# Order of ScalarE's work in a Sturm-count segment: the shifted diagonal directly behind the signs

**Profiler page.** How to read it: one execution, slowest core, us unless ns; L and a number is a source line. 1 busy time by engine, 2 the same in 40 slices (tenths; PEclk the granted TensorE clock), 3 DMA queues, 4 the chain that set the end, 5 groups by cost and what they waited for, 6 DMA issues and landing times. The chain is left out here.

```text
span 4235.4 us, 79792 instructions
## 1 busy us (share of the span) xinstructions
PE 3271.0 (77%) x24066; PEld 2417.1 (57%) x24066; DVE 3317.2 (78%) x21458; ACT 1772.3 (42%) x6701; POOL 99.7 (2%) x185
## 2 busy tenths in 40 slices
PE   5888887777787777777775877877868328999997
PEld 5777776776676666766664544434434314555554
DVE  7988988988898888988888888898889973333332
ACT  2343343333334444433333645655656202444443
POOL 0000000000000000000001000000000001100000
PEclk5555555555555555555555988998989669999999
DMA  3000000000000000000000000000000000000000
GB/s 104 2 2 2 2 2 2 2 2 2 1 2 1 1 1 2 1 1 1 2 1 1 1 1 1 1 1 1 1 1 1 1 20 0 6 6 11 5 6 10
DMA packets 15177, 22.31 MB, mean 5 GB/s; under 512 B 621, under 2 KB 10394, under 8 KB 14234
## 3 DMA queue, kind: packets, MB, share of 16 engines
q1 hardware_dynamic: 14746, 17.20, 1.3%
HBM read 10.90 MB, written 6.29 MB: 4 GB/s over the span
## 5 line engine op out<-in xcount | busy, mean ns | idle before, releaser
L1275 PE MATMUL hh_redc<-hh_rc,g_ones 128*128 128x1 f32 x1020 | 299.2, 362 | 288.8 <-DVE hh_rc L893 288.8
L1244 PEld LDWEIGHTS hh_yps<-hh_XR,g_ag 128*128 128x128 bf16 x11469 | 486.3, 114 | 60.2 <-issue 58.2
L1275 PEld LDWEIGHTS hh_redc<-hh_rc,g_ones 128*128 128x128 f32 x1020 | 255.7, 311 | 356.9 <-DVE hh_rc L893 356.9
L1244 PE MATMUL hh_yps<-hh_XR,g_ag 128*128 128x3 bf16 x11469 | 417.7, 167 | 45.9 <-issue 44.0
L1172 ACT ACTIVATE hh_ry<-hh_z,g_ident 128x1 f32<-128x1 f32 x510 | 150.2, 294 | 671.6 <-DVE hh_z L884 644.7
L1278 PE MATMUL hh_upd<-hh_ry,g_ones 128*128 128x2 f32 x1020 | 284.4, 348 | 94.7 <-DVE hh_ry L905 74.7
L616 PE MATMUL p_gate<-p_hs,g_wihT 128*128 128x256 f32 (+2 forms) x624 | 319.6, 619 | 16.2 <-DVE p_hh L473 9.1
L1278 PEld LDWEIGHTS hh_upd<-hh_ry,g_ones 128*128 128x128 f32 x1020 | 255.4, 311 | 123.0 <-issue 122.5
L532 ACT ACTIVATE p_ga<-p_gate,g_bl 128x256 f32<-128x256 f32 (+2 forms) x312 | 175.5, 564 | 333.1 <-PE p_gate L618 227.8
L1705 DVE TENSOR_TENSOR g_YT<-ew_C,ew_PR 128x56 f32<-128x56 f32 x1280 | 276.9, 216 | 41.7
L1250 PE MATMUL hh_upd<-hh_PNL,g_ident 128*128 128x2 f32 (+30 forms) x990 | 303.1, 398 | 0.0
(11 more groups left out here) (487 smaller groups left out, 7841.1 us busy)
## 6 DMA issues: line engine op xcount, KB each, us to landing
out_dram<-p_ob SPq DMA_DIRECT2D x16, 256.0 KB, 2.3
g_V<-in_adj_dram SPq DMA_DIRECT2D x1, 1024.0 KB, 5.5
lstm_weights<-g_wihT SPq DMA_DIRECT2D x1, 1024.0 KB, 4.0
lstm_weights<-g_whhT SPq DMA_DIRECT2D x1, 1024.0 KB, 6.0
g_wihT<-lstm_weights SPq DMA_DIRECT2D x1, 1024.0 KB, 4.7
g_whhT<-lstm_weights SPq DMA_DIRECT2D x1, 1024.0 KB, 6.9
g_w<-in_L_gnn_W_dram SPq DMA_DIRECT2D x1, 512.0 KB
su_w<-in_L_gnn_W_dram SPq DMA_DIRECT2D x2, 128.0 KB
```

The lines of the kernel that those rows point to most:

```text
L1244: mm = t.matmul(yps[:, 3*mb:3*mb+3], Ab[:, k, nb, mb*P:(mb+1)*P], XH[:, nb, 1::2], start=(nb==kb and k==0), stop=(nb==3 and k==2))
L1275: t.matmul(redc[:, j:j+1], ones[:], rc[:], start=True, stop=True).then_inc(S['redc'], 1)
```

**Starting point.**

| | before |
|---|---|
| time, median of 3 runs | 4237.03 us |
| the profiled execution | 4237.08 us, its span 4235.4 us |
| VectorE busy, share of the span | 3317.2 us, 78% |
| TensorE busy (matmuls) | 3271.0 us, 77% |
| ScalarE busy | 1772.3 us, 42% |
| from 2300 to 2465 us (165 us, the first pass): VectorE, TensorE, ScalarE busy | 138.43, 124.82, 89.64 us |

**Computes.**

```python
L_norm = d_inv_sqrt[:, None] * L * d_inv_sqrt[None, :]
_, U = jnp.linalg.eigh(L_norm)
agg = jnp.einsum('mn,bnd->bmd', U.T, features)
h = jax.nn.relu(agg @ W1 + b1)
out = h @ W2 + b2
return jnp.einsum('nm,bmd->bnd', U, out)
```

**Change tried.** In each segment the activations that make the shifted diagonal are issued directly behind the activation that takes the signs. The evacuation left over from the segment before (`take(late)`), the comparison of the segment before (`equal`) and this segment's evacuations follow. The instructions are the same, and VectorE's and TensorE's programs are unchanged.

```diff
                         a.activation(sgn[:, n%2, :], PR[:, n%3].rearrange("p j l -> p (j l)"),
                                 ACT.Sign).then_inc(S['sgn'], 1)
+                        if k==0:
+                            shifted(4, 8, range(7))
+                        g = (k+1)//4+1
+                        if g<4:
+                            q = (k+1)%4
+                            shifted(4*g, 4*g+4, range(7*q, 7*q+7))
                         take(late)
                         if k:
                             equal(n-1)
-                        if k==0:
-                            shifted(4, 8, range(7))
                         if k==NSEG-1:
                             equal(n)
                         else:
                             now, late = steps(n)[:-1], steps(n)[-1:]
                             take(now[:2])
-                        g = (k+1)//4+1
-                        if g<4:
-                            q = (k+1)%4
-                            shifted(4*g, 4*g+4, range(7*q, 7*q+7))
                         if k<NSEG-1:
                             take(now[2:])
```

**Outcome.** About level: a run takes 0.45% less time than it did.

The kernel took 4217.99 us (median of 5 runs, 4217.65 to 4220.3) against 4237.93 us for the kernel before on the same chip (5 runs, 4235.42 to 4238.7): a ratio of 0.9955, 95% interval 0.9941 to 0.9970. That is 0.45% faster. The profiled execution has a span of 4217.0 us (before: 4235.4). Busy times moved little: VectorE 3317.8 us, TensorE 3265.9, ScalarE 1773.2.

A forecast was written before the change was run, and what follows sets the result against it. VectorE was taken to bound the eigenvalue stage. Of 35.2 us of waits, 4.5 and 3.5 stay, leaving about 27 us, taken as 26: 4211 us, 8 times in 10 between 4201 and 4227.

The forecast's parts named there:

- VectorE bounds the stage, and 35.2 us is the ceiling: Eigenvalue stage: VectorE bounds it; its ten waits for the shifted diagonal, 35.2 us or 0.83%, are all the change can return.
- Lanes behind the signs end 6.3 us earlier in the fourth pass and cover the wait of 5.7 us at segment 8: Fourth pass, segment 6: the last seven lanes end about 2873.5 instead of 2879.8, covering the wait of 5.7 us.
- Of the 9.5 us in the first pass 4.5 us stay, since the signs themselves are late: First pass, longest wait: moved lanes end about 2343.8 instead of 2349.0, so about 5 of 9.5 us go.
- Of the other eight waits 3 to 4 us stay: VectorE's other eight waits for lanes, together 20.0 us: an estimated 3 to 4 us stay where signs are late too.
- The way to the slower side, evacuations 2.3 us later holding up TensorE: Later evacuations delay TensorE's network units, signs and lanes; 1 us lost in 15 places, near 4252 us; chance of slower 0.06.

**Why the prediction was right, and where its size was off.**

The main cause of the measured 0.45%: VectorE, which sets the end of the eigenvalue stage, stood waiting for lanes of the shifted diagonal (the diagonal minus the shift, made for seven of 28 shifts at a time) that ScalarE made behind evacuations waiting for TensorE. Moved directly behind the activation that takes a segment's signs, the lanes came early enough in most places, and VectorE's idle time for them fell from 35.2 to 15.1 us; the stage became 18.3 us shorter, the profiled span 18.4 us. That these waits are the cause, and that within the passes no other engine held VectorE up, was shown by issuing the last lanes of each group one or two segments earlier still: all waits for lanes went, the stage became 33.6 us shorter than before, and the kernel took 4202.83 us against 4240.64 us for the kernel before, measured anew beside it (ratio 0.9913).

- *VectorE bounds the stage, and 35.2 us is the ceiling*: right. The forecast of 4211 us was 7 us too low; its range, 4201 to 4227, holds the measured 4217.99 us.
- *Lanes behind the signs end 6.3 us earlier in the fourth pass and cover the wait of 5.7 us at segment 8*: right but for 0.3 us, which stayed. The lanes ended 6.4 us closer to the signs, and the signs came 1.1 us later behind the end of their segment on VectorE than before.
- *Of the 9.5 us in the first pass 4.5 us stay, since the signs themselves are late*: the mechanism is right, the size off: 5.9 us. The forecast held the signs of segment 2 where they were, 10.1 us behind the end of the segment on VectorE (2330.4 to 2340.5); they came 11.9 us behind it (2329.7 to 2341.6). Ahead of them in ScalarE's queue the evacuation behind the first moved lanes started 1.1 us later (2334.93 instead of 2333.87), and ScalarE then waited 0.98 and 1.12 us for TensorE at evacuations where it had not waited before.
- *Of the other eight waits 3 to 4 us stay*: this is the term that was mis-sized. 8.9 us stayed: 5.0, 3.0 and 0.9. The forecast allowed for signs that were late already, but took the change to make none later. At these three places the lanes ended 1.6, 1.6 and 3.4 us closer to the signs, and the signs came 1.5, 2.5 and 0.7 us later behind the end of their segment on VectorE, so that the waits went from 5.1, 2.1 and 3.6 us to 5.0, 3.0 and 0.9. Where TensorE paces ScalarE's queue, a place further ahead in it isn't time won. Ahead of the 5.0 us the way from one evacuation to the signs took 6.02 us before and 6.03 us after, although 2.27 us of lanes had left it; ScalarE waited for TensorE instead. With one of two products of TensorE's units in that stretch left out it took 3.46 us, and the 5.0 us of wait became 1.0.
- *The way to the slower side, evacuations 2.3 us later holding up TensorE*: it did act, but smaller than feared. TensorE's idle time for the normalisations (ScalarE's work that feeds TensorE's products with the adjacency matrix) rose from 19.6 to 34.1 us, and one wait grew from 2.1 to 3.0 us; in sum the moved lanes gain more. Its price counted 15 places where VectorE asks for lanes; with segment 2 of each pass, whose lanes the change leaves where they were, there are 20.
- What the forecast didn't see: why *directly* behind the signs. With the lanes behind the evacuation left over from the segment before and the comparison, still ahead of the segment's own evacuations, only a ratio of 0.9975 was left, and 28.9 us of waits. The left-over evacuation waits for TensorE as well (2.28 us in the stretch looked at), and directly behind the signs the lanes run in that wait.

The sum would have come out as 35.2 - 5.9 - 0.3 - 8.9 = 20.1 us, less 1.2 us that TensorE's slower products between the first two passes took back; 18.3 us were measured in the stage, the rest being spread over the passes. The misses all go the same way, so no errors cancelled.

The Trainium skill's page Perfetto Trace Analysis, section Optimization Strategy, says to take the regime's engine, look for its gaps and find what blocks it. The trace agrees: 35.2 us of gaps on VectorE set the ceiling, and 15.1 of them were still there to be had.

**What to carry to other kernels.**

An engine that takes its work in order and serves two others should first issue what the bounding engine waits for and what needs nothing itself, right where it would otherwise wait; but how early the result comes can be set by the engine that paces the queue ahead of it, and not by the places that it was moved. So follow the instruction ahead of the moved one back to what releases it. If that is a third engine, try to issue the work a round earlier rather than a few places further ahead: here, one or two segments earlier, that gave 0.87% where the reorder gave 0.45%.

**What the runs showed of the hardware.**

The same `ag` unit (TensorE's product with the adjacency matrix, four products in eight records of the trace), at the same place of the fourth pass, takes more or less time by TensorE's granted clock. TensorE's timeline, before, after, and with the lanes behind the comparison:

```profile
2855.80 3.70 PE L1593 MATMUL ew_ring<-g_AHT,g_V 128*128 128x512 f32 x8 [2.26 <-ACT g_V L1472]
```

```profile
2848.09 5.40 PE L1593 MATMUL ew_ring<-g_AHT,g_V 128*128 128x512 f32 x8 [2.26 <-ACT g_V L1472]
```

```profile
2850.98 6.63 PE L1593 MATMUL ew_ring<-g_AHT,g_V 128*128 128x512 f32 x8 [4.31 <-ACT g_V L1472]
```

The same stretches by windows (busy times of the engines, the granted clock in the sixth place behind the stretch and its length: PE, PEld, DVE, ACT, POOL, clock), in the same order:

```profile
2854.60:2859.50 4.90, 3.70 (x9) 1.63 (x10) 4.48 (x30) 1.15 (x4) 0.00 (x0) 1.00 0.00 0
```

```profile
2848.00:2853.50 5.50, 5.41 (x9) 2.22 (x10) 5.01 (x33) 0.04 (x1) 0.00 (x0) 0.69 0.00 0
```

```profile
2850.90:2857.60 6.70, 6.62 (x9) 2.72 (x10) 6.13 (x39) 0.03 (x1) 0.00 (x0) 0.55 0.00 0
```

Before, the unit runs at the upper level (2.4 GHz) throughout. After, behind the same idle time of 2.26 us, the granted clock is still 1.00 in that idle time and at the unit's start (1.00 from 2845.9 to 2848.4, the unit starts at 2848.09), falls to the lower level (1.2 GHz) some 0.5 us into the unit (0.50 from 2848.7 to 2851.8) and then rises again: 0.69 on average, and the unit takes 1.7 us longer. With the lanes behind the comparison the clock falls within the idle time of 4.31 us (1.00 from 2846.7 to 2850.0, 0.50 from 2850.2 to 2856.8), and the unit has 0.55 and takes 2.9 us longer than before. So here a wait of TensorE came to cost more than itself, and the wait just ahead doesn't alone decide, since 2.26 us came out either way. The Trainium skill's page TensorE: Matmul & The Clock Gate, section HAM oscillation — how this bites in real kernels, says that a long enough wait between short bursts makes the next burst begin at the lower clock. The unit behind 4.31 us agrees; the one behind 2.26 us, which began at 1.00 and lost the clock on the way, is not that case.
